# Channel maps by VectorE's 32x32 transposes with folds, and key maxima brought to all partitions by DMA

## The diff under test

The channel maps are no longer made from fused turned on TensorE. VectorE transposes each chunk of fused in blocks of 32 x 32 (turn_channels), folds the blocks over their channels by sum and by maximum (fold_turned), and for every two chunks TensorE turns one tile of 64 columns (turn_blocks), whose four groups VectorE folds (fold_groups). The maps go to DRAM (store_maps) and come back as windows (load_maps). The folds stand in the steps with a convolution. The last chunk's maps are still made the old way. Key maxima are turned once for a group of ten chunks, stored in DRAM without a split in two parts, and each piece is loaded with a broadcast to 128 partitions on ScalarE's queue (load_maxima). The gates move to steps 8, 12 and 16 from 7, 11 and 15, and the spatial map's place in a step moves with them.

```diff
             def key_maxima(s):
-                dve.tensor_reduce(key_max[:, s, :], x_rows_of(s), AX.X, ALU.max).then_inc(keymax_ready, 1)
-
-
-            def split_maxima(g):
...
+                dve.tensor_reduce(key_max[:, s, :].rearrange("p (j t) -> p t j", t=CT), x_rows_of(s).rearrange(
+                    "p (t j) c -> p t j c", t=CT), AX.X, ALU.max).then_inc(keymax_ready, 1)
...
             def shift_keys(s, n):
                 dve.wait_ge(keys_loaded[s % 2], 16 * fills(s, 2))
-                dve.wait_ge(spread, s * PIECES + n + 1)
+                if s < 2:
+                    dve.wait_ge(first_maxima_loaded[s], 16 * PIECES)
+                else:
+                    dve.wait_ge(maxima_loaded[(s * PIECES + n) % 2], 16 * fills((s - 2) * PIECES + n, 2))
                 r = min(2, JC - 2 * n)
                 piece = piece_of(slot4(s % 2), n)
-                dve.tensor_tensor(piece, piece, spread_bank(s, n)[:, 0:r * C].rearrange(
-                    "p (a r c) -> p a r c", a=1, c=C).broadcast_to([P, CT, r, C]), ALU.subtract).then_inc(spread_used, 1)
+                dve.tensor_tensor(piece, piece, maxima_of(s, n).rearrange(
+                    "p (a r c) -> p a r c", a=1, c=C).broadcast_to([P, CT, r, C]), ALU.subtract).then_inc(keys_shifted, 1)
...
-            def map_rows(s, n):
...
-            def keep_turned_maps(p):
...
+            def turn_channels(s):
+                for t in range(CT):
+                    dve.wait_ge(conv_used[t], conv_before(s) + 1)
+                dve.wait_ge(chans_folded, 2 * s)
+                dve.transpose(turned_px, fused_of(s)).then_inc(px_turned, 1)
+
+            def fold_turned(s):
+                dve.wait_ge(px_turned, s + 1)
+                dve.wait_ge(blocks_turned, s // 2)
+                blocks = turned_px.rearrange("p t (b c) -> p b t c", c=BLOCK)
+                for m, op in enumerate((ALU.add, ALU.max)):
+                    at = m * MAX_AT + s % 2 * BLOCKS
+                    dve.tensor_reduce(block_parts[:, at:at + BLOCKS], blocks, AX.XY, op).then_inc(chans_folded, 1)
+
+
+            def fold_groups(i):
+                dve.wait_ge(blocks_turned, i + 1)
+                dve.wait_ge(maps_stored, 32 * i)
+                for m, op in enumerate((ALU.add, ALU.max)):
+                    dve.tensor_reduce(pair_of(block_maps, i, m), pair_of(turned_blocks(i), i, m).rearrange(
+                        "b (g j) -> b j g", j=BLOCK), AX.X, op).then_inc(blocks_folded, 1)
...
             for s in range(-1, S):
-                if s in GATE_AT:
-                    keep_turned_maps(GATE_AT[s])
                 if s == -1:
 
                     add_attention(0)
...
                     shift_keys(2, 2)
                     for n in range(PIECES):
                         shift_keys(3, n)
-                    split_maxima(1)
                 elif s + 1 < S:
                     add_attention(s + 1)
+                if s in range(3, S - 2, 2):
+                    fold_groups((s - 3) // 2)
                 if 1 <= s < S - 3:
                     shift_keys(s + 3, 0)
-                if s >= 1:
-                    map_rows(s - 1, 0)
+                if s == S - 2:
+                    turn_channels(s - 1)
                 if 1 <= s < S - 1:
                     low_out(s + 1)
-                if s == S - 1:
-                    sigmoid(SPREAD_GATE)
-                if s >= 1:
-                    map_rows(s - 1, 1)
                 if 1 <= s < S - 3:
                     for n in range(1, PIECES):
                         shift_keys(s + 3, n)
-                if s in GATE_AT and s < S - 1:
-                    sigmoid(GATE_AT[s])
+                for n in FOLDS_AT.get(s, ()):
+                    if s != S - 2:
+                        turn_channels(n)
+                    fold_turned(n)
+                    if n % 2 == 0 and s in GATE_AT and s < S - 1:
+                        sigmoid(GATE_AT[s])
+                if s == S - 2:
+                    fold_groups(FOLDED - 2)
+                if s == S - 1:
+                    sigmoid(SPREAD_GATE)
...
             def keep_key_maxima(g):
                 act.wait_ge(maxima_turned, g + 1)
-                act.activation(key_maxT[:, g, :], group_bank[g][0:2 * GJ, 0:C], ACT.Copy).then_inc(key_maxT_ready, 1)
+                act.activation(key_rows[:, g, :], group_bank[g][0:2 * GJ, 0:P], ACT.Copy).then_inc(key_rows_ready, 1)
+                act.wait_ge(key_rows_ready, g + 1)
+                act.dma_start(key_dram[g * 2 * GJ:(g + 1) * 2 * GJ], key_rows[:, g, :]).then_inc(key_stored, 16)
+
+
+            def load_maxima(s, n):
+                r = min(2, JC - 2 * n)
+                first = (s * JC + 2 * n) * CT
+                act.wait_ge(key_stored, 16 * (s // GROUP + 1))
+                loaded = first_maxima_loaded[s] if s < 2 else maxima_loaded[(s * PIECES + n) % 2]
+                act.dma_start(maxima_of(s, n), key_dram[first:first + r * CT].rearrange("(a n) p -> a (n p)", a=1).broadcast_to(
+                    [P, r * C])).then_inc(loaded, 16)
...
+            act.wait_ge(product_done, S - 1)
+            for n in range(PIECES):
+                load_maxima(1, n)
...
             def exp_keys(s, n):
-                act.wait_ge(spread_used, s * PIECES + n + 1)
+                g = s * PIECES + n
+                act.wait_ge(keys_shifted, g + 1)
+                if 2 * PIECES <= g + 2 < S * PIECES:
+                    load_maxima((g + 2) // PIECES, (g + 2) % PIECES)
...
+            def store_maps(i):
+                act.wait_ge(blocks_folded, 2 * i + 2)
+                for m in range(2):
+                    act.dma_start(pair_maps(i, m), pair_of(block_maps, i, m)).then_inc(maps_stored, 16)
+
+            def load_maps(p):
+                at, first, n = map_window(p)
+                act.wait_ge(maps_stored, 32 * min(2 * p + 3, FOLDED))
+                act.wait_ge(att_done, p)
+                act.wait_ge(reset, 9)
+                for m in range(2):
+                    act.dma_start(mapsT[m * MAX_AT + at:m * MAX_AT + at + n, PAD:PAD + W2], map_dram[
+                        m, first * W2:(first + n) * W2].rearrange("(r w) -> r w", w=W2)).then_inc(maps_loaded, 16)
...
-            def spread_maxima(s, n):
...
-            def turn(s, n):
+            def turn_blocks(i):
+                pe.wait_ge(key_rows_ready, 2)
+                pe.wait_ge(chans_folded, 2 * min(2 * i + 2, S - 1))
+                pe.wait_ge(blocks_folded, 2 * i)
+                if i < FOLDED - 2:
+                    pe.wait_ge(att_exp, len([c for c in GATE_AT if c < 2 * i + 3]))
+                pe.transpose(turned_blocks(i), block_parts[:], ident[:]).then_inc(blocks_turned, 1)
...
             for s in range(-1, S):
                 if s + 1 < S:
                     for j in range(JC):
-                        if j == JC - 2 and s in GATE_AT:
-                            spatial_map(GATE_AT[s])
-                        if s == 0 and j in THIRD_SPREAD_AT:
-                            spread_maxima(2, THIRD_SPREAD_AT.index(j))
-                        if j == JC - 1 and 1 <= s < S - 3:
-                            spread_maxima(s + 3, 0)
+                        if j == 1 and s in range(3, S, 2):
+                            turn_blocks((s - 3) // 2)
                         attend(s + 1, j)
-                if s >= 1:
-                    turn(s - 1, 0)
-                if s in GATE_AT and s + 1 == S:
-                    spatial_map(GATE_AT[s])
                 if s >= 0:
                     fuse(s, 0)
+                if s == S - 1:
+                    spatial_map(SPREAD_GATE)
+                    turn_blocks(FOLDED - 1)
+                if s == S - 2:
+                    fuse(s, 1, 0, 4)
+                    turn_blocks(FOLDED - 2)
+                    fuse(s, 1, 4)
+                elif s == S - 1:
+                    fuse(s, 1, 0, 4)
+                    spread_sig(SPREAD_GATE)
+                    fuse(s, 1, 4)
+                elif s >= 0:
+                    fuse(s, 1)
+                    if s in GATE_AT:
+                        spatial_map(GATE_AT[s])
+                if s >= 0 and own(s) and s < LAST_OWN:
+                    convolve(s)
                 if s == 0:
-                    spread_maxima(2, 2)
-                if s >= 1 and s + 3 < S:
-                    spread_maxima(s + 3, 1)
-                if s >= 1:
-                    turn(s - 1, 1)
-                if s in GATE_AT and s + 1 == S:
-                    spread_sig(GATE_AT[s])
-                if s >= 0:
-                    fuse(s, 1)
-                if s >= 1 and s + 3 < S:
-                    spread_maxima(s + 3, 2)
-                if s + 1 in GATE_AT:
-                    turn_maps(GATE_AT[s + 1], s)
-                if s == 0:
-                    for n in range(PIECES):
-                        convolve(0, 2 * n, 2 * n + 2)
-                        spread_maxima(3, n)
-                    convolve(0, 2 * PIECES)
```

(123 more changed lines are left out.)

120 lines of the change are left out of this document (51 added, 69 removed).

## The computation

```python
# layer 0: linear attention and a 1x1 convolution
v = x.reshape(B, C, N)
key_sm = softmax(v, axis=1)            # over channels: needs a maximum for each pixel
q_sm = softmax(v, axis=2)
vq = einsum('bcn,bdn->bcd', v, q_sm)
out = einsum('bcn,bcd->bnd', key_sm, vq).reshape(B, C, H, W)
x = conv1x1(gamma * out + x, conv_w, conv_b)
# layer 1: haar transform, gates, inverse transform
fused = relu(bn(conv1x1(concat(haar_dwt(x)), fusion_w, fusion_b)))
sp_in = concat([mean(fused, axis=1), max(fused, axis=1)])   # the channel maps
spatial_out = sigmoid(conv7x7(sp_in, sa_w)) * fused
ch_map = sigmoid(mlp(mean_hw(spatial_out)) + mlp(max_hw(spatial_out)))
projected = relu(bn(conv1x1(ch_map * spatial_out, proj_w, proj_b)))
result = haar_idwt(projected) + x
```

## The kernel as it stood

| | before |
|---|---|
| time, median of 3 | 734.13 us |
| profiled execution's own time | 734.1 us |
| its span, slowest core | 732.1 us |
| TensorE busy | 669.9 us (92%) |
| VectorE busy | 558.5 us (76%) |
| ScalarE busy | 384.0 us (52%) |
| GpSimd busy | 438.7 us (60%) |
| granted clock, cores 0 to 3 and 4 to 7 | 0.99; 0.982 to 0.986 |
| transposes of fused on TensorE (L1495) | x160, 23.8 us |
| products that spread key maxima (L1380) | x100, 22.5 us |
| reductions of turned fused on VectorE (L783, L784) | x80, 54.3 us |
| split of key maxima on VectorE (L666, L669) | x8, 3.4 us |
| small stores of a gate on ScalarE's queue | x3, 5.4 us to landing |

### Its profile

The page is one execution under the profiler, slowest core; times in us unless marked ns, Lnnn a source line. Parts: engine busy times, 40 slices in busy tenths (PEclk is TensorE's granted clock), DMA queues, the critical chain, the costliest instruction groups (busy, mean ns, idle before and its releaser), DMA issues.

```text
span 732.1 us, 11751 instructions; the slowest of 8 cores (729.1 to 732.1 us)
## 1 busy us (share of the span) xinstructions
PE 669.9 (92%) x4555; PEld 636.1 (87%) x4555; DVE 558.5 (76%) x858; ACT 384.0 (52%) x520; POOL 438.7 (60%) x170
## 2 busy tenths in 40 slices
PE   0789989979879899999999999999999999889995
PEld 0567778867768799999999999999999999889995
DVE  5899999999996567747473867577675766679987
ACT  1344435444444466564554556655575564376663
POOL 0789988979887665536362635555554633007876
PEclk9999999999999899999999999999999999999998
DMA  8953445334242637746556585557545548335995
GB/s 230 281 150 115 129 116 144 112 104 140 77 143 73 179 110 242 186 151 185 173 154 207 144 252 145 154 161 201 174 131 177 156 145 248 123 134 171 262 359 216
DMA packets 70023, 123.60 MB, mean 169 GB/s; under 512 B 2688, under 2 KB 60688, under 8 KB 66640
## 3 DMA queue, kind: packets, MB, share of 16 engines
q1 hardware_dynamic: 69440, 120.86, 55.1%
q10 hardware_dynamic: 528, 1.98, 1.1%
HBM read 96.61 MB, written 26.23 MB: 168 GB/s over the span
## 4 chain that ended last, share of the span: by engine, by line
PE 70%; DVE 21%; POOL 3%; DMA 3%; issue 2%; ACT 0%; SPq 0%; DVEq 0%; POOLq 0%
PE psum L1440 53%; DVE tile_max L634 10%; PE psum L1349 6%; PE psum L1354 4%; PE psum L1495 2%; DVE chan_max L645 2%; DMA out<-result 2%; PE psum L1380 2%; POOL expo L994 1%; DVE result L931 1%; PE psum L1334 1%; DMA early_rows<-in_x_rows 1%; DVE vqT L679 1%; PE psum L1512 1%; PE psum L1326 1%
## 5 line engine op out<-in xcount | busy, mean ns | idle before, releaser
L1008 POOL TENSOR_TENSOR key_lo<-load_ring,key_hi 128x1024 fp32r<-128x1024 f32 (+1 forms) x57 | 107.9, 1909 | 163.1 <-ACT key_hi L1121 163.1
L1440 PE MATMUL psum<-vq_hi,key_hi 128*128 128x258 f32 x380 | 109.4, 288 | 1.5 <-DVE vq_lo L751 1.5
L1440 PE MATMUL psum<-vq_lo,key_hi 128*128 128x258 f32 x380 | 107.7, 284 | 0.0
L1440 PE MATMUL psum<-vq_hi,key_lo 128*128 128x258 f32 x380 | 107.4, 283 | 0.0
L1440 PE MATMUL psum<-o_hi,g_hi 128*128 128x320 f32 x320 | 102.8, 321 | 0.0
L1440 PE MATMUL psum<-o_lo,g_hi 128*128 128x320 f32 x320 | 98.9, 309 | 0.0
L1440 PE MATMUL psum<-o_hi,g_lo 128*128 128x320 f32 x320 | 98.9, 309 | 0.0
L1014 POOL TENSOR_TENSOR o_lo<-out,o_hi 128x1280 fp32r<-128x1280 f32 x20 | 79.6, 3978 | 29.7 <-ACT o_hi L1129 29.7
L764 DVE RECIPROCAL attn_inv<-psum 128x2 f32<-128x2 f32 x100 | 17.0, 170 | 100.6 <-PE psum L1440 100.4
L768 DVE SCALAR_TENSOR_TENSOR out<-psum,attn_inv,out 128x256 f32<-128x256 f32 x200 | 87.6, 479 | 3.7 <-DVE attn_inv L764 0.2
L708 DVE TENSOR_TENSOR load_ring<-load_ring,psum 128x1024 f32<-128x1024 f32 (+1 forms) x60 | 62.0, 1036 | 27.5 <-PE psum L1380 27.4
(11 more groups left out here) (206 smaller groups left out, 1880.5 us busy)
## 6 DMA issues: line engine op xcount, KB each, us to landing
out<-in_x_pos SPq DMA_DIRECT2D x20, 1280.0 KB, 7.4
load_ring<-in_x_keys SPq DMA_DIRECT2D x20, 1280.0 KB, 8.0
y_scratch<-y_out SPq DMA_DIRECT2D x20, 640.0 KB, 4.8
out<-result SPq DMA_DIRECT2D x19, 640.0 KB, 9.6
load_ring<-in_x_rows SPq DMA_DIRECT2D x8, 1280.0 KB, 7.9
late_rows<-in_x_rows SPq DMA_DIRECT2D x4, 1280.0 KB, 7.5
last_rows<-in_x_rows SPq DMA_DIRECT2D x4, 1280.0 KB, 7.7
load_ring<-y_scratch SPq DMA_DIRECT2D x4, 1280.0 KB, 11.5
```

The costliest lines, as they stand in the source:

```text
L1008: pool.tensor_tensor(piece_of(by_place(key_lo_of(s)), n), piece_of(slot4(s % 2), n), piece_of(by_place(key_hi_of(s)), n).bitcast(F32), ALU ...
L1440: last = pe.matmul(dst, a, x, start=(n == 0), stop=(n == 3 * len(pairs_) - 1))
```

## On the chip

Slower: a run takes 4.2% more time than it did.

The changed kernel took 770.82 us, median of four runs (759.71 to 776.68), beside 734.32 us for the kernel before: a ratio of 1.0415, 95% interval 1.0254 to 1.0575. By the ratio that is 764.8 us, 31 us slower, where 709 us was forecast.

What follows compares the result with a forecast made beforehand. The prediction took TensorE to bound the kernel from about 250 to 620 us, with VectorE bounding the first stage. Sum: 734.1 - 25.6 - 1.9 + 3 = 709.6; it predicted 709 us, range 702 to 719.

Steps and rivals of the forecast that it cites:

- what TensorE sheds in its full stretch: From about 250 to 620 us: 38 transpose groups (16.3 us) and 90 spreading products (10.8) go, 1.5 returns; 25.6 us saved.
- the 1.9 us of the first stage: First stage, VectorE busy 68.98 of 70 us: half of the split of key maxima stood there, 1.9 us saved.
- the price of the transposes: VectorE, per chunk: a transpose and two folds of 640 elements at 0.8 us each, 2.4 for 2.7 us.
- The rival that it named as strongest: VectorE's 32-element block work several times slower, some 10 us a chunk, TensorE waiting; near 745 us; chance of slower 0.04.
- In steady steps the loads run ahead: Loads in steady steps: they run ahead despite 5.4 us per small store and 6.0 per broadcast load.
- two places where they would not: Step 1's maxima, asked for only after product 18 (perhaps 1 us), and the last gate's maps (about 2 us).
- It keeps its slack of 14 us in 50: VectorE in TensorE's full stretch (busy 35.89 of 50 us in 400 to 450): keeps its slack, stays off the path.
- The losses at the ends: Given back for late loads: perhaps 1 us at step 1's maxima, about 2 us before the last spatial map; 3 summed.
- the transposes' share of the sum: TensorE's full stretch: 38 groups of fused transposes go (16.3 us), less 1.5 us for small block_parts transposes coming back.

## Looking back

### Why the prediction was wrong

**Main cause.** The kernel is slower because the key maxima come to VectorE through SBUF by DMA: the subtraction that reads them collides there with GpSimd's work, and their loads come late. With the changed channel maps alone, and the maxima spread by TensorE into PSUM as before, it took 0.9895 of the kernel before (725.8 us for 733.5); with the maxima by DMA as well it took 1.0415 (764.8 us). That half of the change costs 39 us, although it takes products off TensorE. In steps, each from one kernel to the next:

| the kernel, with | us | step |
|---|---|---|
| kernel before | 733.5 | |
| new channel maps | 725.8 | -7.7 |
| no spreading products, operand still in PSUM, no loads | 714.7 | -11.1 |
| operand in SBUF | 738.7 | +24.0 |
| loads issued, not waited for | 749.6 | +10.9 |
| loads waited for | 764.8 | +15.2 |

The steps are less sure than their decimals. The 714.7 is one run; over cores of like clock the operand's place is 21 us. The 764.8 is sure to 12 us, so the last step is too. Some 4 us of the +10.9 may be a wait that the experiment itself added, and would then belong to the last step. And TensorE's granted clock was lower in the stretch with the longest wait (0.81 to 0.84 from 250 to 300 us in the changed kernel, for 0.99 to 1.00): what that adds to each step isn't separated.

**Right: what TensorE sheds in its full stretch.** The forecast took 25.6 us out of that stretch, for transposes of 0.43 us per group of four and spreading products of 0.12 us. With the new maps, the operand in PSUM and no loads, the second stage (from the forming of vq to the channel statistics) took 379.0 to 382.4 us on the four cores with a clock of 0.98 or more, 380.6 in the mean, and 403.9 in the mean in the kernel before: 23 us less. In the changed kernel itself none of it reached the end: there the stage took 419.6 to 444.8 us.

**Missed: the 1.9 us of the first stage.** This term was half of a split of the key maxima that is listed with 3.4 us, so 1.7; the trace of the kernel before has 2.7 us of it inside the first stage. In the mean of the cores vq was formed at 243.2 us before, at 242.2 on the four cores above, and at 244.1 in the changed kernel. There, on the slowest core, the three subtractions of step 1 took 6.94 us beside GpSimd's work, for 3.1 before, ahead of the last update of vq.

**Right: the price of the transposes.** The forecast gave 0.8 us each to a transpose and two folds of 640 elements; they took 0.83 and 0.815 us. The rival that it named as strongest, folds over 32-element blocks several times slower than flat ones, didn't happen.

**Wrong: "In steady steps the loads run ahead".** This, said of the loads of maxima, failed, and with it the count of two places where they would not. A load of 256 KB took 8.4 us from issue to landing in the median, and one of 128 KB 4.7 us; the forecast had 6.0 us, from a load of 640 KB for the gate. The keys of a step are handled in three pieces, each with a load of its maxima. A load is issued when the piece two before it has been subtracted, and the second and third pieces of a step are subtracted back to back. So in a steady step the third piece's load had 2.5 us of lead for a trip of 4.7 us or more, and the folds and attention updates queued behind it. VectorE waited 62.9 us in all on the slowest core, 19 times, and 25.9 us, 7 times, on the core that waited least.

One wait is common to all cores and is the longest on each, 15.7 to 19.6 us: a third place, at the start of the second stage. There ScalarE's program has eight copies of y_out ahead of the load of step 3's third piece, so that it was issued 10 us after its buffer was free and took another 10.8 us to land. From 250 to 300 us TensorE was busy for 33.6 to 36.5 us on the eight cores, where it was busy for 49.8 before. Taking all waits for loads away, with the loads still issued, gave back about 15 us; this place alone was not tried.

**Wrong: "It keeps its slack of 14 us in 50" (of VectorE).** The forecast counted the reductions that VectorE loses and the folds that it gets, and put nothing for the subtraction's second operand moving from PSUM to SBUF. That is the largest miss. A subtraction of 1024 elements went from 1.21 to 2.28 us in the mean, all subtractions together from 62.0 to 108.4 us. The low part of the output, with both operands in SBUF already, went from 1534 to 2490 ns; with the new maps alone it took 1903, so part of this comes with the maps, perhaps by its earlier place in the step. With no loads, VectorE was busy for 46.0 of 50 us with the operand in SBUF and 37.6 with it in PSUM, so 4 us of slack in place of 12. Moving this one operand back to PSUM was worth 24 us (21 by cores of like clock); moving it to SBUF in the kernel before, with nothing else changed, cost about 21 us at like clock.

The mechanism is in the timeline of the changed kernel. VectorE's subtraction started at 405.39 us, 0.08 us after a GpSimd instruction that ran to 408.25, and ended at 409.34: 1.09 us later, about what it takes alone (1.21). In the kernel before, the subtraction from PSUM at 409.49 took 1.21 us while GpSimd's low part ran from 406.86 to 411.17. The Trainium skill states this in "SBUF — State Buffer", section "SBUF: two separate sides": VectorE and GpSimd share a port pair by an exclusive lock, held for the whole instruction, and an instruction of VectorE with two inputs in SBUF takes part in it against one of GpSimd that reads SBUF. By that rule, the trace agrees in this row: 3.95 us is the rest of GpSimd's instruction (2.86) and its own 1.1. GpSimd's low part, too, took 2.94 us at its shortest in the kernel before and 4.31 where VectorE's own low part of 1.48 us started with it.

The order of starts doesn't settle every case. In the kernel before with the operand moved to SBUF, one subtraction took its 1.21 us at 401.74 inside a GpSimd instruction that is recorded from 399.04 to 405.75, and only the next, at 403.86, was held up. Why GpSimd did not go first there stays open.

**The losses at the ends.** The forecast set 1 us aside for the maxima of step 1 and 2 us for the last gate's maps. VectorE's wait for the first was 0.3 to 1.2 us over the cores, as forecast. The second wasn't isolated; TensorE shows no wait for the load of those maps.

**A gain that came out smaller.** The new maps alone gave 7.7 us by the ratio, where the transposes' share of the sum was 14.8. In the profiled runs the second stage took 391.8 us for 403.9 in the mean of the cores, so 12 us did arrive there. What lies behind the stage took 1 us longer, and the time is that of the slowest core: the cores' spans lie 7.4 us apart (715.1 to 722.5), for 3.0 before.

### What to carry to other kernels

Before moving an operand of a two-operand VectorE instruction from PSUM to SBUF, look at what GpSimd runs at that time: the operand's place can double the instruction, and a timeline of both engines shows it. TensorE products that write PSUM cost 0.12 us each here; the DMA that replaced them cost 8 us of latency, waits in VectorE's and ScalarE's queues, and traffic. Size a prefetch by the shortest distance between two uses, not by the mean over a step, and look at what the issuing engine does ahead of the load: here that alone held one load back by 10 us.

### What the runs showed of the hardware that was not expected

- A subtraction on VectorE with both operands in SBUF took 3.95 us for 1.21 when GpSimd had started 0.08 us before it, and the reverse: GpSimd's low part took 6.71 us in one place, where its mean had been 3.98 and its shortest 2.94.
- A broadcast load of 256 KB from a 2 KB source took 8.4 us in the median beside 1280 KB loads on the other queue that took 7.6 and 8.9 us: the small one was no faster.
- The transpose of 128 x 640 float32 in 32 x 32 blocks took 0.83 us, about as long as a reduction of the same size (0.815 us).
